# Local projection ahead of the output gate, and sixteen unread products during the input load

### What does this kernel compute?

```python
x = x + hybrid(layernorm(x))

def hybrid(x):                       # the lines that matter
    h = rmsnorm(x, norm1_w)
    local = silu(depthwise_conv(h) + conv_b) @ pw_w.T
    q, k, v = split(h @ qkv_w.T)     # then elu + 1 on q and k, by heads
    den = maximum(sum(q * decay_scan(k)), 1e-6)
    o = q * decay_scan(k * v) / den
    g = sigmoid(o @ out_gate_w.T + out_gate_b)
    o = g * o + (1 - g) * v
    attn = o @ out_proj_w.T
    gmix = sigmoid(concat(local, attn) @ gate_w.T)
    x = x + gmix * local + (1 - gmix) * attn
    ...                              # rmsnorm and a gated FFN follow
```

### What does the change do?

Sixteen products of the averager with itself, 128x128 each, are put ahead of the first layer norm's products, as soon as the averager has been set; they write bank 7, and nothing reads them. The local projection moves ahead of the output gate, directly behind the denominators. The output gate writes half 1 (the banks of the denominators) instead of half 0, so its sigmoid reads half 1, and the output projection, which writes half 1 too, waits for that sigmoid as well.

```diff
+            pe.wait_ge(S["const_ready"], 1)
+            for i in range(16):
+                pe.matmul(ps[:, 7, 0:D], averager[:, :], averager[:, :], start=True, stop=True)
             layer_norm(0, 0)
...
             project(1, head_sum[:, :], lambda b: SQ[:, b, :], ("qk", 0), "den")
-            project(0, w("out_gate"), lambda b: Q[:, b, :], ("o_2", 0), "og_mm", ("silu", 0))
-            project(0, w("pw"), lambda b: C[:, b, :], ("silu", 0), "local", ("sig", 0))
+            project(0, w("pw"), lambda b: C[:, b, :], ("silu", 0), "local")
+            project(1, w("out_gate"), lambda b: Q[:, b, :], ("o_2", 0), "og_mm", ("den_1", 0))
             for b in range(NB):
                 pe.wait_ge(S["og_3"], b + 1)
+                pe.wait_ge(S["sig"], b + 1)
                 pe.matmul(bank(1, b), w("out_proj"), Q[:, b, :], start=True, stop=False, skip_group_check=True).then_inc(S["at_mm"], 1)
...
-            function(ACT.Sigmoid, lambda b: E[:, b, :], lambda b: bank(0, b), ("og_mm", 0), "sig", bias=w("gate_b"))
+            function(ACT.Sigmoid, lambda b: E[:, b, :], lambda b: bank(1, b), ("og_mm", 0), "sig", bias=w("gate_b"))
```

### What does the profiler show before the change?

How to read it: one execution, slowest core, us unless ns; L and a number is a source line. 1 busy time by engine, 2 the same in 40 slices (tenths; PEclk the granted TensorE clock), 3 DMA queues, 4 the chain that set the end, 5 groups by cost and what they waited for, 6 DMA issues and landing times.

```text
span 640.0 us, 22976 instructions
## 1 busy us (share of the span) xinstructions
PE 600.4 (94%) x10044; PEld 370.6 (58%) x10044; DVE 430.7 (67%) x1010; ACT 360.5 (56%) x853; POOL 331.8 (52%) x355
## 2 busy tenths in 40 slices
PE   5797989988789999999999999999999999999987
PEld 2243434544556666676564757666655767665675
DVE  0597643466686767778766667787666778676674
ACT  3847563253566564656656565665555666655541
POOL 7000040036667676655768575657776566656530
PEclk9797999999999999999999999999999999999999
DMA  6060000000010110001011100001110000000001
GB/s 191 0 188 12 1 0 1 1 0 2 1 36 19 36 43 28 3 4 36 15 40 36 36 2 3 19 21 35 36 35 19 2 4 4 2 4 2 4 4 67
DMA packets 6355, 15.82 MB, mean 25 GB/s; under 512 B 1018, under 2 KB 1336, under 8 KB 6000
## 3 DMA queue, kind: packets, MB, share of 16 engines
q1 hardware_dynamic: 5808, 14.18, 7.0%
q0 software_dynamic: 448, 0.17, 0.4%
HBM read 12.48 MB, written 1.90 MB: 22 GB/s over the span
## 4 chain that ended last, share of the span: by engine, by line
PE 81%; DVE 10%; ACT 5%; issue 2%; DMA 1%; SPq 0%; DVEq 0%
PE ps L594 18%; PE ps L579 14%; PE ps L547 10%; PE ps L637 9%; PE ps L618 7%; PE ps L646 2%; PE ps L653 2%; DVE neg_max L1227 2%; PE ps L406 2%; ACT PROB L936 2%; DVE PT L1237 2%; PE ps L445 2%; PE ps L441 2%; PE ps L442 2%; DVE ORM L1245 1%
## 5 line engine op out<-in xcount | busy, mean ns | idle before, releaser
L372 POOL TENSOR_TENSOR PROB<-PROB,inv_sum 128x512 f32<-128x512 f32 x256 | 262.4, 1041 | 165.2 <-DVE inv_sum L1231 165.2
L936 ACT ACTIVATE PROB<-ps,neg_max 128x512 f32<-128x512 f32 x256 | 174.7, 685 | 90.7 <-DVE neg_max L1227 90.5
L1227 DVE TENSOR_REDUCE neg_max<-ps 128x1 f32<-128x512 f32 x256 | 173.2, 680 | 6.1 <-PE ps L579 4.7
L1237 DVE COPY PT<-ps 128x512 f32<-128x512 f32 x128 | 88.5, 692 | 93.5 <-PE ps L594 91.1
L594 PE MATMUL ps<-ident,PROB 128*128 128x128 f32 x1024 | 140.9, 280 | 4.0 <-DVE PT L1237 3.4
L594 PEld LDWEIGHTS ps<-ident,PROB 128*128 128x128 f32 x1024 | 111.5, 142 | 56.8 <-POOL PROB L372 28.1
L943 ACT ACTIVATE PT<-ps 128x512 f32<-128x512 f32 x128 | 76.0, 594 | 100.0 <-PE ps L594 98.7
L579 PE MATMUL ps<-RK,QR 64*32 64x512 f32 (+11 forms) x2048 | 98.9, 488 | 0.0
L337 POOL TENSOR_TENSOR X<-X,XN 128x512 f32<-128x512 f32 x8 | 10.0, 1270 | 109.0 <-DVE C L1022 73.5
L579 PEld LDWEIGHTS ps<-RK,QR 64*32 64x32 f32 x2048 | 31.6, 106 | 57.4 <-issue 53.5
L1231 DVE RECIPROCAL inv_sum<-row_sum 128x1 f32<-128x1 f32 x256 | 40.5, 158 | 30.0 <-ACT PROB L936 30.0
(11 more groups left out here) (228 smaller groups left out, 598.5 us busy)
## 6 DMA issues: line engine op xcount, KB each, us to landing
XN<-q_all SPq DMA_DIRECT2D x48, 128.0 KB
RV<-relv_all SPq DMA_DIRECT2D x1, 2560.0 KB, 12.9
WL<-weights_in SPq DMA_DIRECT2D x1, 1060.0 KB, 9.7
X<-x_in SPq DMA_DIRECT2D x4, 256.0 KB, 3.9
q_all<-QB SPq DMA_DIRECT2D x3, 256.0 KB, 2.0
out<-X SPq DMA_DIRECT2D x3, 256.0 KB, 2.5
W<-weights_in SPq DMA_DIRECT2D x1, 708.5 KB, 11.8
RK<-relk_all SPq DMA_DIRECT2D x2, 256.0 KB
```

The costliest lines, as they stand in the source:

```text
L372: pool.tensor_tensor(prob, prob, inv_sum[:, n % 2, r:r + 1].to_broadcast([P, SEQ]), ALU.mult).then_inc(S["norm"], 1)
L936: act.activation(PROB[:, n % 2, r, :], ps[:, bank_of(n, r), :], ACT.Exp, bias=neg_max[:, n % 2, r:r + 1], accum_out=row_sum[:, n % 2, r:r ...
L1227: dve.tensor_reduce(neg_max[:, n % 2, r:r + 1], ps[:, bank_of(n, r), :], AX_X, ALU.max, negate=True).then_inc(S["max"], 1)
L1237: dve.tensor_copy(PT[:, t // 2 % SLOTS, :, r, P * (t % 2):P * (t % 2 + 1)], ps[:, 2 * PAIRS[n % 3][2] + r % 2, :].rearrange("p (c q) -> p ...
```

### How long did it take before?

| what | value |
|---|---|
| median of 3 runs | 640.77 us (639.79 to 642.66) |
| profiled execution, own time | 641.79 us |
| its span in the profile | 640.0 us |
| mean granted TensorE clock | 0.987 |
| TensorE busy | 600.4 us (94%) |
| VectorE busy | 430.7 us (67%) |
| ScalarE busy | 360.5 us (56%) |
| GpSimd busy | 331.8 us (52%) |
| chain that ended last | PE 81%, DVE 10%, ACT 5%, issue 2%, DMA 1% |

### What was predicted before the run?

Up to about 70 us the chain of waits runs TensorE, ScalarE, VectorE in turn, with TensorE often idle or at its lower clock. Early part 2.0 plus gate 0.4 gives 2.4 us, 640.8 to 638.4; range 635.7 to 641.0.

### What happened to the run time?

The edit hardly moved the run time (-0.37%).

The changed kernel took 637.94 us (median of 20 runs, 635.40 to 642.14); the kernel before, timed beside it, took 641.04 us (20 runs, 636.89 to 643.65). The medians are 3.1 us apart. The ratio on record is 0.9963 with a 95% interval of 0.9945 to 0.9981: 2.4 us less, between 1.2 and 3.5. Single runs of either kernel spread over nearly 7 us, more than twice the difference of the medians, so where the time went is read from the stages of the trace. The profiled execution took 638.08 us; its span is 636.3 us.

The account below looks back on a forecast made before the run.

Parts of the forecast that it names:

- The early products: Ahead of the first layer norm: products run from about 1.2, means end at 11.4 instead of 13.4, 2.0 us gained.
- the end of the products: Early products' 32 passes: an estimated 21 in the slow stretches, 11 more in 1.4 us, ending near 8.0.
- The gate: Output gate: ends about 58.9 instead of 61.6, 2.7 us earlier; cold output projection returns about 2.4, net 0.3 to 0.4.
- the first projections start cold as before: First projections, behind the layer norm: the 2.0 us gained early carries through to them, and they still start cold.
- The strongest way to slower: Early part: small products do not raise the clock, end at 9.4, means start cold 2.6 us later; about 643 us.
- the other way to a larger gain: Wait behind the output gate: if the clock survives the new gap, the total is 636.0 us.
- The sum of 2.4 us: Whole kernel: 2.0 from the early part plus 0.4 from the gate, 640.8 to 638.4 us.

### Why the kernel became faster, and why the prediction held

**The cause.** The kernel became 2.4 us faster (ratio 0.9963, interval 0.9945 to 0.9981) because TensorE is kept at work until shortly before the input lands and then mostly meets it at the higher clock. The sixteen unread products alone, with the gate left as it was, gave ratio 0.9966 (0.9942 to 0.9990); the new order alone gave 1.0009 (0.9988 to 1.0030). In the trace the eight 512-column passes of the mean took 6.59 us before, 3.58 in the changed kernel, 3.70 with the products alone, and 6.13 with only four products, which left TensorE idle for 4.40 us before x came. It does not come out so in every execution. In one of the three profiles with sixteen early products, that of the kernel with eight further products behind the gate, the input came 2.12 us after the early products had ended, and the means took 5.31 us. The Trainium skill ("TensorE: Matmul & The Clock Gate", What's actually happening) says that the low clock is the default state and that activity releases it. The durations agree: 6.59 and 6.13 us where TensorE had stood idle for 4.40 us or more just ahead of the means, 3.58 and 3.70 where its work had ended 1.13 us earlier or less.

**The early products.** The prediction was that they run from about 1.2 to 8.0 us, delay the means by 1.2 us, shorten them to 3.45, and so gain 2.0. They ran from 1.06 to 7.36; the means began at 7.35, 0.53 us later than before, and H started 2.48 us earlier. The mechanism was right; the term that was off is the end of the products, put 0.6 us too late. It counted 5.5 us of slow passes, 21 of the 32, and about 6.9 us in all; the 32 passes took 6.30. At 0.26 us for a slow pass (eight took 2.08 us with four products) and 0.13 for a fast one (32 took 4.1 us), that is by estimate 17 slow passes, in 4.4 us. The length of a slow stretch is not one number: by estimate from the time lost ((6.16 - 3.45) x 2 and (6.59 - 3.45) x 2) it was 5.4 us at the gate and 6.3 at the means of the kernel before. The prediction also took the landing of x as fixed at 6.82. In the five profiles where the means waited for x they began between 6.82 and 9.17, so the gain of one execution depends on how the end of the products (7.0 to 7.8 us with sixteen) falls against the landing. When the products ended 1.13 us ahead of it, that was harmless; when they ended 2.12 us ahead, the means took 5.31 us.

**The gate.** The prediction was that the gate gains 2.7 us by running at the full clock, that the output projection then runs cold (at the lower clock) behind an idle 3.9 us and returns 2.4, net 0.3 to 0.4. The handing back is what happened, and its sizes were off: in the changed kernel the gate products went from 6.16 to 3.70 us, a gain of 2.5, and the output projection from 3.70 to 5.40, so 1.7 us came back. The apparent net of 0.77 us from the first gate product to the mix (13.73 to 12.96) cannot be put down to the order. With the old order and the early products that stretch was 12.96 as well, because the gate was slow for less time (5.40 us instead of 6.16), and the new order alone brought no gain in the total. The sums, of one profile each, show how alike the two orders are:

| kernel | gate | VectorE behind it | output projection | sum, us |
|---|---|---|---|---|
| before | 6.17 | 3.85 | 3.70 | 13.73 |
| products alone, old order | 5.41 | 3.85 | 3.70 | 12.96 |
| changed | 3.70 | 3.87 | 5.40 | 12.96 |
| new order alone | 3.70 | 3.87 | 5.40 | 12.96 |
| changed, gap filled | 3.70 | 3.86 | 3.70 | 11.26 |

(Gate and projection from the chain and the timeline, the middle from what is left between them; a hundredth can be lost in rounding.) Either way the chain holds one group of eight passes that is cold in part, one warm one and 3.9 us of VectorE and ScalarE work. The new order moves the cold group from ahead of VectorE's work to behind it. Eight unread products in that wait made both groups warm and took 1.70 us out of the stage. In that kernel's total (ratio 0.9950, interval 0.9924 to 0.9975) the step is not separated from the changed kernel's 0.9963.

**The rest of the prediction.** That the first projections start cold as before held (5.90 us for eight passes, 6.16 before). The strongest way to slower, that the small products do not raise the clock, did not occur; the other way to a larger gain, that the clock survives the new gap, did not either. The sum of 2.4 us met the ratio's 2.4, and that is partly luck. The interval reaches from 1.2 to 3.5, and two errors of 0.4 to 0.5 us went opposite ways: the early part was worth 2.48 us in the profile instead of 2.0, and the gate nothing that could be measured instead of 0.4.

**What stays open.** Whether the new order is worth a few tenths of a us: the interval for it alone allows 0.8 us faster and 1.9 slower. Why x lands between 6.8 and 9.2 us was not tried. Nor is it known what decides whether TensorE slows down again near the end of the kernel: of two groups of 128 passes there, one took 3.21 us in the changed kernel's profile instead of the 1.92 before, and the other 5.28 with the products alone instead of the 3.61 before. That execution with the products alone was therefore no shorter than the one of the kernel before (641.81 and 641.79 us), and its gain shows only over many runs.

### What carries over to other kernels?

If the first products wait for a load, keep TensorE at work on something unread right up to the landing; what counts is that no long idle stretch is left just before the data come (1.13 us was harmless here and 2.12 was not, in one profile each). When products are moved into one idle stretch, look for the idle stretch that they leave: if it is as long, the cold start has only moved, and the durations of all groups between two fixed points (here gate to mix) must be added before a gain is claimed. Read cold starts from the duration of equal passes, since a mean clock of 0.987 before and after shows nothing of them.

### What did the hardware show beside this?

- The granted clock is printed as 1.00 for the first 18 us of the kernel before, while its eight mean passes took 6.59 us and the eight equal passes behind them 3.45: at the start of an execution the column need not show the lower level. In one other profile, where the means took 5.31 us behind 2.12 us of idle time, it did (0.50 from 10 to 12 us).
- An idle 2.08 us ahead of the FFN cost the clock in two of the six profiles (0.53 and 0.62 in the stretches behind it in one of them) and not in the other four; an idle 3.9 us near the gate cost it in all five that had one, and an idle 4.5 us ahead of the key projection in all six (5.38 to 6.16 us for eight passes). The same idle time of 3.95 us ahead of the same gate gave 6.16 us in one kernel and 5.40 in another. The Trainium skill ("TensorE: Matmul & The Clock Gate", What's actually happening) says that the number of cold products at the start of a kernel varies from run to run of that kernel. The two lengths of the gate fit that, though they are from two kernels and not from its start.
- The clock can fall after the work has resumed: in the changed kernel at about 60.8 us, half a microsecond into the output projection.
